# Linear attention as a pipeline over 128 tokens, and transposes by transposing DMA transfers, in a two-layer macaron block

## The chip, the cores and the metric

The kernel runs as one program on all eight cores of one Trainium2 chip. Each core computes one of the eight sequences of the batch, with no traffic between cores. The metric is the device time of the slowest core, in microseconds (us). TensorE (PE) multiplies, VectorE (DVE), ScalarE (ACT) and GpSimd (POOL) work elementwise, SyncE (SP) only issues transfers.

## What is computed

```python
x = x + 0.5 * ffn0(layernorm(x))          # x: [2048, 1024] per core
x = x + linear_attention(layernorm(x))    # 16 heads of 64, causal
x = x + 0.5 * ffn0(layernorm(x))
x = x + 0.5 * ffn1(layernorm(x))
x = x + softmax_attention(layernorm(x))   # one head of 1024, not causal
x = x + 0.5 * ffn1(layernorm(x))
# ffn: (silu(x @ Wg.T) * (x @ Wu.T)) @ Wd.T, 3072 hidden, int weights / 127
# linear attention: q, k = softplus(.) + 1e-6; per token t
#   kv += k_t v_t^T; z += k_t; out_t = (q_t kv) / (q_t z + 1e-6); then Wo
```

## The kernel before

x stays in SBUF in float32 (R), as 16 tiles of 128 tokens. Each layer norm has statistics on DVE (`dve_stats`), 1/sqrt on ACT (`act_rs`), and the normalised tile in bfloat16 from DVE (`dve_apply`, two buffers XNK in turn). That tile must stand with its columns on the partitions for the matmuls that read it, in XT. A tile's turn is eight 128x128 transposes on PE against an identity (`pe_turn`) into one PSUM bank and one copy PSUM to XT on ACT (`act_xev`). Six norms give 96 turns, numbered n = 0 to 95.

The stages follow one another on each engine in the order in which the program writes them: FFN, linear attention (`pe_l0`, `act_l0`, `dve_l0`), FFN, FFN, softmax attention (`pe_l1` and so on), FFN. An FFN is 96 units (gate and up, 16 matmuls of 512 columns) and 64 down products of 12 matmuls, on three pairs of PSUM banks. Its turns stand between the units of the first and the last quarter.

**Linear attention** goes in four blocks of 512 tokens. First q and k for the block, channels on partitions (16 groups of 8 matmuls, then exp, min, ln, and add/max on ACT and DVE), and v. Then, tile by tile (t = 0 to 15): eight transposes of k on PE (L363) and a copy on ACT to KTK; three groups of heads, (0, 1, 2), (3, 4, 5), (6, 7) in pairs, each with scores (`scores`, L277), the causal mask on DVE (`mask`, L767), `heads` (L293 to L300: state times q, masked scores times v, and the new state terms), `norm` and `sadd` on DVE; eight transposes of the normalised output OTK on PE (L390) and a copy to OT; and in the next tile the output projection `wo` (L266), whose sum `res` adds to R.

**Softmax attention**, tile by tile (i = 0 to 15): scores of 128 against 2048 tokens (L486), row maximum on DVE (L892), exp on ACT (L653) to PP, 16 transposes of PP on PE (L504) with one copy on ACT and one on DVE to PTB, and for i below 12 two groups of the next block's q (L450) into the banks P2 that the product with v (`pv`, L474) also uses, one tile later.

POOL issues the weight transfers, SP issues the loads of x, one bias, and the stores of y.

Of the kernel before, what the change touches and what calls it, by code (L numbers as in the profile page):

```python
# [31 lines left out]
HB = (18432, 0, 0, 24576)  # L32

WQ, WK, WV, WO = 24576, 32768, 40960, 0
QT, KT, V65, KTK, AM, OTK, SBD = 8192, 12288, 16384, 20544, 21568, 22336, 50176
OT = (23360, 49152)

MQ, WV1, QP, WKT, VT, WQT = 0, 43008, 8192, 16384, 24576, 8192
BV, PTB, PP = 6144, 43008, 45056

XNK, TMP = 51216, 53264

# [6 lines left out]

GROUPS = ((0, 1, 2), (3, 4, 5), (6, 7))  # L50

# [7 lines left out]
        "p_q", "a_ex", "v_mn", "a_ln", "v_sp", "p_v", "a_v", "p_kt", "a_kt", "p_a", "v_mask",  # L59
        "p_os", "v_den", "v_rd", "v_norm", "v_sadd", "a_sb", "p_ot", "a_ot", "p_wo", "v_wo",  # L60

        "p_v1", "v_v1", "p_m", "a_m", "p_wuc", "v_wuc", "v_ub", "p_q1", "v_q1", "p_r", "v_rt",
        "p_s", "v_mx", "v_mm", "v_mt", "v_bi", "a_p", "p_t6", "p_t7", "a_pt", "v_pt", "p_pv",
# [3 lines left out]
def build():  # L67
    nc = bass.Bass("TRN2", target_bir_lowering=False)
    ctx = contextlib.ExitStack()
    S = {n: ctx.enter_context(nc.semaphore(n)) for n in SEMS}  # L70
    SX = [ctx.enter_context(nc.semaphore(f"d_x{i}")) for i in range(NTL)]
# [57 lines left out]

    def ffn_order():  # L130
# [32 lines left out]

    def ffn_freed(e, f, use):

        if use < 3:
            if f == 2:
                e.wait_ge(S["v_res"], 128 + use - 2)
            return
        w = ORDER[use - 3]  # L170
        if len(w) == 3:
            e.wait_ge(S["v_h"], 96 * f + NUNIT[w])
        else:
            e.wait_ge(S["v_res"], 64 * f + 16 * w[0] + w[1] + 1)

    def hid(f, g, h, b):

        return HB[f] + (h * 2048 + b * 512 if g < 3 else (b % 2) * 3072 + h * 512)

    def turned_after(f, g, h, b):  # L180

        if g == 0 and f in (0, 3) and b < 3 and h >= 2:
            return 16 * FLN[f] + 4 * b + 2 + h
        if g == 3 and f < 3 and b and 2 <= h < (6 if b < 3 else 4):
            return 16 * (FLN[f] + 1) + 4 * b - 6 + h
        if f == 1 and g == 0 and b == 0 and h < 2:
            return 16 * 2 + 14 + h
        if f == 2 and g == 0 and 1 <= 6 * b + h <= 6:
            return 16 * 3 + 9 + 6 * b + h
        return None  # L190
# [11 lines left out]
    def late_bank(f, n):  # L202
        return 7 if n // 16 == 2 else 6 + n % 2

    def pe_ffn(e, f, last):
        p = FLN[f]
# [5 lines left out]
        if f == 1:  # L212
            e.wait_ge(S["v_mask"], 48)
            e.wait_ge(S["v_norm"], 48)
            e.wait_ge(S["v_sadd"], 48)
        for use, w in enumerate(ORDER):
            pr = PAIR[(FSTART[f] + use) % 3]
            g = w[0]
            ffn_freed(e, f, use)
            if len(w) == 3:  # L220
                h, b = w[1], w[2]
                k = 24 * f + 6 * g + h
                c = GU[f] + (k % 6) * 2048
                e.wait_ge(S[f"gu{k % 6}"], 16 * (k // 6 + 1))
                if f == 3 and use == 2:
                    e.wait_ge(S["v_r1"], 16)
                if g == 0 and h == 0:
                    e.wait_ge(S["x_ev"], 16 * p + 4 * b + 4)
                for dc in range(8):
                    m = e.matmul(pr[:, 0:512], u(c + dc * 128, 128),  # L230
                                 XT[:, dc * T + b * 512:dc * T + b * 512 + 512],
                                 start=dc == 0, stop=dc == 7)
                m.then_inc(S["p_gate"], 1)
                for dc in range(8):
                    m = e.matmul(pr[:, 512:1024], u(c + 1024 + dc * 128, 128),  # L235
                                 XT[:, dc * T + b * 512:dc * T + b * 512 + 512],
                                 start=dc == 0, stop=dc == 7)
                m.then_inc(S["p_u"], 1)
                n = turned_after(f, g, h, b)
                if n == 46:  # L240
                    e.wait_ge(S["a_ot"], 16)
                elif n is not None:
                    e.wait_ge(S["x_ev"], n if n == 47 else n - 1)
                if n is not None:
                    pe_turn(e, n, late_bank(f, n))
# [12 lines left out]
    ROT6 = (2, 3, 4, 5, 0, 1)  # L258

    def pe_l0(e):  # L260
        def wo(t, half):
            e.wait_ge(S["a_ot"], t + 1)
            if t or half:
                e.wait_ge(S["v_wo"], 2 * t + half)
            for ec in range(8):
                m = e.matmul(bank(6), u(OT[t % 2] + ec * 128, 128),  # L266
# [3 lines left out]
        def scores(t, g):  # L270
            m3, c = 3 * t + g, t % 4
            e.wait_ge(S["v_mask"], m3)
            for k, pr in enumerate(GROUPS[g]):
                for par in range(2):
                    q = slice(64 * par, 64 * par + 64)
                    o = pr * 512 + c * 128
                    m = e.matmul(P0[:, par * 512 + k * 128:par * 512 + k * 128 + 128],  # L277
                                 U[q, KT + o:KT + o + 128], U[q, QT + o:QT + o + 128],
                                 start=True, stop=True)
            m.then_inc(S["p_a"], 1)  # L280

        def heads(t, g):
            m3, c = 3 * t + g, t % 4
            e.wait_ge(S["v_mask"], m3 + 1)
            e.wait_ge(S["a_kt"], t + 1)
            e.wait_ge(S["a_sb"], 2 * t)
            if m3 >= 2:
                e.wait_ge(S["v_norm"], m3 - 1)
                e.wait_ge(S["v_sadd"], m3 - 1)
            ob, sb_ = 2 + m3 % 2, 4 + m3 % 2  # L290
            for k, pr in enumerate(GROUPS[g]):
                v = V65 + c * 1040 + pr * 130
                e.matmul(bank(ob)[:, k * 130:k * 130 + 130],  # L293
                         u(QT + pr * 512 + c * 128, 128), u(SBD + pr * 130, 130),
                         start=True, stop=False, skip_group_check=True)
                for par in range(2):
                    e.matmul(bank(ob)[:, k * 130 + par * 65:k * 130 + par * 65 + 65],
                             u(AM + par * 384 + k * 128, 128), u(v + par * 65, 65),
                             start=False, stop=par == 1, skip_group_check=True)
                m = e.matmul(bank(sb_)[:, k * 130:k * 130 + 130], u(KTK + pr * 128, 128),  # L300
                             u(v, 130), start=True, stop=True)
            m.then_inc(S["p_os"], 1)

        for j in range(4):
            for g in range(24):
                b = ROT6[g % 6]
                if g < 6:
                    if j == 0:
                        e.wait_ge(S["v_res"], 62 + g // 2)
                    elif g < 2:  # L310
                        e.wait_ge(S["v_norm"], 12 * j)
                    elif g < 4:
                        e.wait_ge(S["v_sadd"], 12 * j)
                    else:
                        e.wait_ge(S["v_mask"], 12 * j)
                elif g < 22:
                    e.wait_ge(S["v_sp"], 16 * j + g - 5)
                else:
                    e.wait_ge(S["a_v"], 8 * j + g - 21)
# [750 lines left out]
```

## Time and profile before

| | before |
|---|---|
| median of 3 runs (lowest, highest) | 2926.5 us (2926.18, 3339.39) |
| the profiled execution | 2925.51 us |
| its span on the slowest core | 2923.9 us |
| spans of the other cores | 2920.3 us and more |
| PE / DVE / ACT / POOL busy | 2753.0 / 1106.2 / 622.8 / 71.7 us |
| mean granted TensorE clock | 0.968 |

The stages of the span, by the first PE instruction of each: the first FFN to 547.3 us, linear attention to 995.2, two FFNs to 2002, softmax attention to 2412.5 (its tile loop from 2109.9), the last FFN to the end. The clock is given as a share of full speed, 2.4 GHz; its other level is 1.2 GHz. In a timeline a row is an instruction or a run of equal ones, and a bracket at the end gives the time the engine had been idle and who released it. The difference of two starts is what a group costs when nothing stalls; the printed duration holds some 0.16 us of pipeline more.

### The profile page before, as it was taken

How to read it: one execution, taken by the hardware profiler on the slowest of the kernel's cores; microseconds unless marked ns; L12 is line 12 of the kernel's file. 1: busy time of each engine (PE TensorE's matmuls, PEld its weight loads, DVE VectorE, ACT ScalarE, POOL GpSimd, SP SyncE). 2: the span in 40 equal slices, each digit the busy share in tenths (PEclk: the TensorE clock that was granted, in tenths of full speed). 3: DMA queues.
4: the chain of work that ended last, by engine and by line, in shares of the span. 5: the costliest groups of instructions: out<-in, count | busy, mean ns of one | idle time of the engine just before them, and what ended most of it. 6: DMA issues, size and time to landing. Idle time of an engine off the chain costs nothing.

```text
span 2923.9 us, 37796 instructions; the slowest of 8 cores (2920.3 to 2923.9 us)
## 1 busy us (share of the span) xinstructions
PE 2753.0 (94%) x14216; PEld 1297.5 (44%) x14216; DVE 1106.2 (38%) x1703; ACT 622.8 (21%) x1090; POOL 71.7 (2%) x125
## 2 busy tenths in 40 slices
PE   6999999968768799999999999999999999999999
PEld 2444444434434344444444444444444444444444
DVE  4323235654554422323442231355244442313233
ACT  3210103424424211010331101032122223010110
POOL 0000000000000000000000000000000000000000
PEclk9999999978878799999999999999999999999999
DMA  7241430100003022122032415300000030422122
GB/s 182 44 73 22 80 50 16 29 1 1 1 1 65 1 44 44 22 51 37 2 65 44 73 24 85 63 4 1 1 1 1 1 63 3 65 38 43 29 51 87
DMA packets 35422, 110.04 MB, mean 38 GB/s; under 512 B 2736, under 2 KB 2864, under 8 KB 35248
## 3 DMA queue, kind: packets, MB, share of 16 engines
q0 software_dynamic: 30064, 90.19, 18.9%
q1 hardware_dynamic: 5184, 17.44, 1.7%
q8 instruction: 121, 1.98, 0.3%
q14 instruction: 53, 0.43, 0.1%
HBM read 189.41 MB, written 8.39 MB: 68 GB/s over the span
## 4 chain that ended last, share of the span: by engine, by line
PE 91%; DVE 4%; issue 2%; DMA 1%; ACT 1%; SPq 0%; DVEq 0%; ACTq 0%; POOLq 0%
PE P L230 22%; PE P L235 22%; PE P L252 22%; PE P L474 4%; PE P L486 4%; PE P L330 4%; PE P L266 3%; PE P L450 2%; PE P L338 2%; PE P L409 2%; PE P L198 1%; DMA R<-x 1%; PE P L428 1%; DVE SM L680 1%; DVE SF L798 1%
## 5 line engine op out<-in xcount | busy, mean ns | idle before, releaser
L230 PE MATMUL P<-XT,U 128*128 128x512 bf16 x3072 | 728.7, 380 | 15.2 <-ACT XT L541 8.9
L235 PE MATMUL P<-XT,U 128*128 128x512 bf16 x3072 | 726.6, 379 | 0.0
L252 PE MATMUL P<-U 128*128 128x512 bf16 x3072 | 667.6, 379 | 0.0
L726 DVE TENSOR_TENSOR U<-U,P 128x512 bf16<-128x512 bf16 x384 | 263.9, 687 | 1010.2 <-PE P L235 977.4
L562 ACT ACTIVATE U<-P 128x512 bf16<-128x512 f32 x384 | 229.2, 597 | 1527.4 <-PE P L230 1527.2
L235 PEld LDWEIGHTS P<-XT,U 128*128 128x128 bf16 x3072 | 301.0, 98 | 363.7 <-issue 2.2
L252 PEld LDWEIGHTS P<-U 128*128 128x128 bf16 x3072 | 300.6, 98 | 362.5
L230 PEld LDWEIGHTS P<-XT,U 128*128 128x128 bf16 x3072 | 298.3, 98 | 366.4 <-issue 20.5
L712 DVE SCALAR_TENSOR_TENSOR R<-P,R 128x1024 f32<-128x1024 f32 x256 | 312.7, 1221 | 313.4 <-PE P L252 313.4
L680 DVE BATCH_NORM_STATS2 SM<-R 128x6 f32<-128x512 f32 x192 | 123.1, 683 | 16.4 <-DMA R<-x 10.6
L541 ACT ACTIVATE XT<-P 128x1024 bf16<-128x1024 bf16 x96 | 97.8, 1023 | 147.4 <-PE P L198 147.4
L330 PE MATMUL P<-XT,U 128*128 128x512 bf16 x512 | 118.6, 389 | 0.0
L474 PE MATMUL P<-U 128*128 128x512 bf16 x512 | 114.8, 383 | 2.9 <-ACT U L661 2.9
L486 PE MATMUL P<-XT,U 128*128 128x512 bf16 x512 | 113.1, 379 | 3.4 <-DVE U L863 3.4
L956 POOL DMA_DIRECT2D U<-gu_h x96 | 51.6, 539 | 2069.2 <-PE P L235 1158.5
L266 PE MATMUL P<-U 128*128 128x512 bf16 x256 | 79.7, 468 | 4.1 <-ACT U L627 1.4
L198 PE MATMUL P<-IDN,U 128*128 128x128 bf16 x768 | 59.7, 223 | 24.1 <-DVE U L693 24.1
L693 DVE TENSOR_SCALAR U<-R,SM 128x1024 bf16<-128x1024 f32 x96 | 77.3, 808 | 7.1 <-ACT SM L536 6.7
L474 PEld LDWEIGHTS P<-U 128*128 128x128 bf16 x512 | 50.5, 99 | 64.4 <-issue 5.3
L767 DVE TENSOR_TENSOR U<-P,MSK 128x768 bf16<-128x768 f32 (+1 forms) x48 | 41.6, 866 | 98.9 <-PE P L277 98.9
L486 PEld LDWEIGHTS P<-XT,U 128*128 128x128 bf16 x512 | 49.6, 98 | 63.6 <-issue 4.8
L330 PEld LDWEIGHTS P<-XT,U 128*128 128x128 bf16 x512 | 50.7, 100 | 59.7 <-issue 5.0
(84 smaller groups left out, 1282.2 us busy)
## 6 DMA issues: line engine op xcount, KB each, us to landing
U<-gu_h POOLq DMA_DIRECT2D x96, 512.0 KB, 6.1
U<-dn_h POOLq DMA_DIRECT2D x16, 1536.0 KB, 12.7
R<-x SPq DMA_DIRECT2D x16, 512.0 KB, 18.1
y<-R SPq DMA_DIRECT2D x16, 512.0 KB, 2.7
U<-wv_h POOLq DMA_DIRECT2D x2, 2048.0 KB, 26.0
U<-wk_h POOLq DMA_DIRECT2D x1, 2048.0 KB, 26.6
U<-wq_h POOLq DMA_DIRECT2D x1, 2048.0 KB, 24.8
U<-wo_h POOLq DMA_DIRECT2D x1, 2048.0 KB, 15.1
```

What stands on the lines that cost most here:

```text
L230: m = e.matmul(pr[:, 0:512], u(c + dc * 128, 128), XT[:, dc * T + b * 512:dc * T + b * 512 + 512], start=dc == 0, stop=dc == 7)
L235: m = e.matmul(pr[:, 512:1024], u(c + 1024 + dc * 128, 128), XT[:, dc * T + b * 512:dc * T + b * 512 + 512], start=dc == 0, stop=dc == 7)
L252: m = e.matmul(pr[:, half * 512:half * 512 + 512], u(hid(f, g, h, b) + (i % 4) * 128, 128), u(WD[f] + h * 1024 + half * 512, 512), start=h ...
L266: m = e.matmul(bank(6), u(OT[t % 2] + ec * 128, 128), u(WO + ec * 1024 + half * 512, 512), start=ec == 0, stop=ec == 7)
L330: m = e.matmul(bank(b), u(w + dc * 1024, 128), XT[:, dc * T + j * 512:dc * T + j * 512 + 512], start=dc == 0, stop=dc == 7)
L474: m = e.matmul(P2[:, half * 512:half * 512 + 512], u(PTB + sc * 128, 128), u(VT + sc * 1024 + half * 512, 512), start=sc == 0, stop=sc == 15)
L486: m = e.matmul(bank(b), u(QP + (j % 2) * 4096 + ec * 512 + c * 128, 128), XT[:, ec * T + b * 512:ec * T + b * 512 + 512], start=ec == 0, s ...
L541: e.activation(ap3(XT, 8 * T, i * 128, [[T, 8], [1, 128]]), bank16(b).rearrange("p (c n) -> p c n", c=8), AF.Copy).then_inc(S["x_ev"], 1)
L562: e.activation(u(TMP + (un % 3) * 512, 512), pr[:, 0:512], AF.Silu, scale=INV127).then_inc(S["a_silu"], 1)
L680: m = e.bn_stats(sm(b + 6 * h, 6), R[:, i * D + h * 512:i * D + h * 512 + 512])
L712: e.scalar_tensor_tensor(rt, pr[:, 0:1024], S_DOWN, rt, op0=ALU.mult, op1=ALU.add).then_inc(S["v_res"], 1)
L726: e.tensor_tensor(u(hid(f, g, h, b), 512), u(TMP + (un % 3) * 512, 512), pr[:, 512:1024], op=ALU.mult).then_inc(S["v_h"], 1)
```

## The change

1. All turns but the first 16 leave PE and ACT. SP issues a transposing transfer (`dma_start_transpose`, 128 x 1024 bfloat16, 256 KB, SBUF to SBUF) from XNK straight to XT, once the old contents of XT are no longer read and the fourth turn before has landed. `dve_apply` now waits until the turn before the last has landed.
2. Linear attention is one pipeline over the tiles. q and k are made with tokens on partitions, like v; k needs no transposing back. Per tile, SP issues four transposing transfers: the layer norm's turn of tile t - 2, k and q of tile t + 1, OTK of tile t. The groups of tile t stand between the projections of tile t + 1. The masked scores AM have two buffers, projections and `wo` share three banks in turn.
3. Tile 15's groups stand between the first three units of the FFN that follows.
4. In softmax attention one transposing transfer of 128 x 2048 (512 KB) replaces the 16 transposes and both copies; PTB has two buffers; q of the next block goes to banks 6 and 7. The last FFN's first unit stands ahead of `pv(15)`; SP issues turns 80 to 83 ahead of the last of these transfers.
5. Hidden buffers, the order of the loads of wq and wk, and the points where the second FFN's first weights are loaded are moved to fit.

```diff
+    def x_there(e, n):
+        if n < 16:
+            e.wait_ge(S["x_ev"], n + 1)
+        else:
+            e.wait_ge(XD[n % 4], 16 * (n // 4 - 3))
...
+        for t in range(15):
+            proj("k0", t + 1)
+            scores(t, 0)
+            proj("k1", t + 1)
+            heads(t, 0)
+            scores(t, 1)
+            if t:
+                wo("o0", t - 1)
+            proj("q0", t + 1)
+            heads(t, 1)
+            scores(t, 2)
+            proj("q1", t + 1)
+            if t:
+                wo("o1", t - 1)
+            heads(t, 2)
+            proj("v0", t + 1)
+            proj("v1", t + 1)
...
-        if n >= 2 and (n < 80 or n >= 94):
-            e.wait_ge(S["p_xt"], min(n - 1, 80))
+        if 2 <= n < 18:
+            e.wait_ge(S["p_xt"], n - 1)
+        elif n >= 94:
+            x_there(e, n - 16)
+        elif 18 <= n < 80:
+            x_there(e, n - 2)
...
+        for i, kind in enumerate(("k0", "k1", "q0", "q1")):
+            mn(kind, 0)
+            dve_apply(e, 28 + i)
+            fin(kind, 0)
...
+        turns(16, 32)
+        for t in range(-1, 16):
+            if t >= 2:
+                turns(32 + t - 2, 32 + t - 1)
+            if t < 15:
+                turn_kq(t + 1)
+            if t >= 0:
+                e.wait_ge(S["v_norm"], 3 * t + 3)
+                if t >= 2:
+                    e.wait_ge(S["p_wo"], 2 * t - 2)
+                e.dma_start_transpose(ap3(U, UW, OT + (t % 2) * 1024, [[128, 8], [1, 128]]),
+                                      u(OTK, 1024)).then_inc(S["d_ot"], 16)
...
+        for i in range(NTL):
+            if i == 15:
+                turns(80, 84)
+            e.wait_ge(S["a_p"], 4 * i + 4)
+            if i >= 2:
+                e.wait_ge(S["p_pv"], i - 1)
+            e.dma_start_transpose(ap3(U, UW, PTB[i % 2], [[128, 16], [1, 128]]),
+                                  u(PP, 2048)).then_inc(S["d_pt"], 16)
```

**PE in linear attention.** Before, the part of a tile (t with t mod 4 = 2) from the scores of its second group on: L293 to L300 are `heads`, L277 `scores`, L198 a turn, L390 the transposes of OTK, L363 those of the next k.

```order
L277 MATMUL P<-U 128x128 x6
L266 MATMUL P<-U 128x512 x8
L293 MATMUL P<-U 128x130
...
L277 MATMUL P<-U 128x128 x4
L198 MATMUL P<-IDN,U 128x128 x8
L293 MATMUL P<-U 128x130
...
L390 MATMUL P<-IDN,U 128x128 x8
L363 MATMUL P<-IDN,U 128x128 x8
```

After the change, one pass of the loop over tiles: L338 is `proj`, L365 `scores`, L385 to L394 `heads`, L349 `wo`.

```order
L365 MATMUL P<-U 128x128 x6
L338 MATMUL P<-U,XT 128x512 x8
L385 MATMUL P<-U 128x130
...
L365 MATMUL P<-U 128x128 x6
L349 MATMUL P<-U 128x512 x8
L338 MATMUL P<-U,XT 128x512 x8
...
L365 MATMUL P<-U 128x128 x4
L338 MATMUL P<-U,XT 128x512 x8
L349 MATMUL P<-U 128x512 x8
...
L338 MATMUL P<-U,XT 128x512 x24
```

Between each `scores` and its `heads` there now stand 8 or 16 matmuls of 512 columns, and no transposes stand on PE.

**PE at the end of softmax attention.** Before: L486 scores, L474 `pv`, L504 transposes of PP, L198 four turns, L230 and L235 the first gate and up.

```order
L486 MATMUL P<-XT,U 128x512 x32
L474 MATMUL P<-U 128x512 x32
L504 MATMUL P<-IDN,U 128x128 x16
L198 MATMUL P<-IDN,U 128x128 x32
L474 MATMUL P<-U 128x512 x32
L230 MATMUL P<-XT,U 128x512 x8
L235 MATMUL P<-XT,U 128x512 x8
```

After: L524 scores, L512 `pv`, L252 and L261 gate and up.

```order
L524 MATMUL P<-XT,U 128x512 x32
L512 MATMUL P<-U 128x512 x32
L252 MATMUL P<-XT,U 128x512 x8
L261 MATMUL P<-XT,U 128x512 x8
L512 MATMUL P<-U 128x512 x32
L252 MATMUL P<-XT,U 128x512 x8
L261 MATMUL P<-XT,U 128x512 x8
```

The first unit moved ahead of the last `pv`, in the place of the transposes and turns.

**SP.** Before, it had only the loads and stores. After, in a pass of linear attention, L1077 is the layer norm's turn, L1086 k, L1091 q, L1110 OTK; at the end L1124 is the transfer of PP.

```order
L1077 DMA_TRANSPOSE XT<-U 128x8x128
L1086 DMA_TRANSPOSE U<-U 128x8x128
L1091 DMA_TRANSPOSE U<-U 128x8x128
L1110 DMA_TRANSPOSE U<-U 128x8x128
...
L1124 DMA_TRANSPOSE U<-U 128x16x128 x15
L1077 DMA_TRANSPOSE XT<-U 128x8x128 x4
L1124 DMA_TRANSPOSE U<-U 128x16x128
```

All transposing transfers stand on this one queue, in this order.

## Rows read from the trace of the kernel before

**Rows 1.** Windows: stretch, us, busy of PE, PEld, DVE, ACT, POOL, granted clock, DMA share, GB/s
```profile
547.00:995.00 448.00, 334.80 (x2210) 174.31 (x2209) 233.08 (x521) 168.60 (x279) 4.43 (x8) 0.81 0.07 12
1500.00:2002.00 502.00, 502.00 (x2423) 231.52 (x2421) 176.56 (x222) 90.52 (x151) 14.34 (x24) 1.00 0.28 46
2110.00:2419.00 309.00, 290.79 (x1536) 139.15 (x1534) 137.46 (x265) 74.14 (x182) 4.04 (x7) 0.99 0.09 16
```
**Rows 2.** Timeline of PE, linear attention, one tile: start, duration, engine, line, operation, [idle]
```profile
735.16 1.01 PE L363 MATMUL P<-IDN,U 128*128 128x128 bf16 x8 [1.32 <-ACT U L627]
736.54 3.29 PE L266 MATMUL P<-U 128*128 128x512 bf16 x8
...
740.28 0.34 PE L277 MATMUL P<-U 64*128 64x128 bf16 x6
740.77 1.89 PE L266 MATMUL P<-U 128*128 128x512 bf16 x8
742.50 0.22 PE L293 MATMUL P<-U 128*128 128x130 bf16 x1
...
743.12 0.28 PE L277 MATMUL P<-U 64*128 64x128 bf16 x4
743.34 0.62 PE L198 MATMUL P<-IDN,U 128*128 128x128 bf16 x8
745.39 0.22 PE L293 MATMUL P<-U 128*128 128x130 bf16 x1 [1.43 <-DVE U L767]
...
749.40 1.01 PE L390 MATMUL P<-IDN,U 128*128 128x128 bf16 x8 [3.50 <-DVE U L785]
```
**Rows 3.** Timeline of PE, softmax attention, its first scores, one tile, its end
```profile
2109.88 7.07 PE L486 MATMUL P<-XT,U 128*128 128x512 bf16 x32
...
2153.68 7.07 PE L474 MATMUL P<-U 128*128 128x512 bf16 x32
2160.59 1.06 PE L504 MATMUL P<-IDN,U 128*128 128x128 bf16 x16
2162.30 3.61 PE L450 MATMUL P<-XT,U 128*128 128x512 bf16 x16 [0.66 <-DVE R L885]
2165.75 7.07 PE L486 MATMUL P<-XT,U 128*128 128x512 bf16 x32
...
2412.48 1.89 PE L230 MATMUL P<-XT,U 128*128 128x512 bf16 x8
```
**Rows 4.** Timeline of PE, a turn in the second FFN
```profile
1443.44 0.61 PE L198 MATMUL P<-IDN,U 128*128 128x128 bf16 x8
1443.88 1.89 PE L230 MATMUL P<-XT,U 128*128 128x512 bf16 x8
```
**Rows 5.** Groups by line, whole span: busy, mean ns | idle before and its releasers
```profile
L230 PE MATMUL P<-XT,U 128*128 128x512 bf16 x3072 | 728.7, 380 | 15.2 <-ACT XT L541 8.9 <-DMA U<-gu_h 6.4
```
**Rows 6.** Groups by shape in linear attention, DVE
```profile
L753 DVE SCALAR_TENSOR_TENSOR U<-U,P 128x512 bf16<-128x512 bf16 x64 | 43.7, 688 | 13.3 <-ACT U L592 13.3
...
L767 DVE TENSOR_TENSOR U<-P,MSK 128x768 bf16<-128x768 f32 x32 | 30.6, 958 | 97.2 <-PE P L277 97.2
```
**Rows 7.** DMA issues: queue, operation, count, KB each, median us to landing
```profile
R<-x SPq DMA_DIRECT2D x16, 512.0 KB, 18.1
y<-R SPq DMA_DIRECT2D x16, 512.0 KB, 2.7
U<-bv_h SPq DMA_DIRECT2D x1, 512.0 KB, 8.1
IDN<-identb SPq DMA_DIRECT2D x1, 32.0 KB, 1.8
```
**Rows 8.** Timeline of DVE, the start of linear attention
```profile
552.74 1.54 DVE L693 TENSOR_SCALAR U<-R,SM 128x1024 bf16<-128x1024 f32 x2
```
**Rows 9.** Timeline, softmax attention: last maximum on DVE, last exp on ACT of one tile
```profile
2308.23 0.69 DVE L892 TENSOR_REDUCE SM<-P 128x1 f32<-128x512 f32 x1 [1.03 <-PE P L486]
...
2312.32 0.69 ACT L653 ACTIVATE U<-P,SM 128x512 bf16<-128x512 f32 x1
```

More of the change, by code:

```diff
@@ L221, in pe_ffn @@
                 h, b = w[1], w[2]
[L222 to L238, printed above, removed]
+                pe_gate(e, f, use, w)
+                pe_up(e, f, use, w)
                 n = turned_after(f, g, h, b)
[L240 to L243, printed above, removed]
                 if n is not None:
-                    pe_turn(e, n, late_bank(f, n))
+                    e.wait_ge(S["x_ev"], n - 1)
+                    pe_turn(e, n, turn_bank(n))
             else:
@@ L837, in dve_l0 @@
-        res(15, 0)
-        res(15, 1)
-        e.wait_ge(S["v_wo"], 32)
-        dve_stats(e, 32 + 15)
-        dve_apply(e, 32 + 15)
+        for i, kind in enumerate(("k0", "k1", "q0", "q1")):
+            mn(kind, 0)
+            dve_apply(e, 28 + i)
+            fin(kind, 0)
+        for t in range(15):
+            mask(t, 0)
+            mn("k0", t + 1)
+            if t >= 2:
+                dve_apply(e, 32 + t - 2)
+            den(t, 0)
+            fin("k0", t + 1)
+            mask(t, 1)
+            rec(t, 0)
+            mn("k1", t + 1)
+            norm(t, 0)
+            sadd(t, 0)
+            if t:
+                res("o0", t - 1)
+            fin("k1", t + 1)
+            den(t, 1)
+            mn("q0", t + 1)
+            mask(t, 2)
+            rec(t, 1)
+            norm(t, 1)
+            sadd(t, 1)
+            fin("q0", t + 1)
+            mn("q1", t + 1)
+            den(t, 2)
+            rec(t, 2)
+            fin("q1", t + 1)
+            norm(t, 2)
+            sadd(t, 2)
+            if t:
+                res("o1", t - 1)
+                stats(t - 1)
@@ new lines, in dve_l0 @@
+        mask(15, 0)
+        dve_apply(e, 45)
+        den(15, 0)
+        dve_mult(e, 1, 0, ORDER[0])
+        mask(15, 1)
+        rec(15, 0)
+        norm(15, 0)
+        res("o0", 14)
+        den(15, 1)
+        mask(15, 2)
+        rec(15, 1)
+        norm(15, 1)
+        dve_mult(e, 1, 1, ORDER[1])
+        res("o1", 14)
+        den(15, 2)
+        rec(15, 2)
+        norm(15, 2)
+        stats(14)
+        dve_mult(e, 1, 2, ORDER[2])
+        dve_apply(e, 46)
+        res("o0", 15)
+        res("o1", 15)
@@ L941, in pool_group @@
         l = f // 2
-        for h in range(6):
+        for h in range(2 if f == 1 and g == 0 else 0, 6):
             k = 24 * f + 6 * g + h
```

657 lines of the change are left out of this document (334 added, 323 removed).

## Prediction

> **What bounds the kernel now.** I read the page's table of engines first. PE is busy for 94% of the span and DVE for 38%, so time can only come from work that PE stops doing or from PE's idle time. The windows say where the idle time is [rows 1]. In the third FFN PE is busy for all of the stretch at full clock, 1.00. In linear attention it is busy for 334.8 of 448 us, at a granted clock of 0.81. In softmax attention it is busy for 290.8 of 309 us. These two attention stages are where waits can be removed.
>
> The timeline of one tile of linear attention shows why [rows 2]. From one L363 to the next L390 it takes 14.2 us, and PE stops ahead of L363 (1.32 us, the copy to OT), ahead of the last `heads` (1.43 us for the mask) and ahead of L390 (3.50 us for the normalised output). The chain is projection, mask, product, norm, transpose, copy, with one tile in hand at a time. Behind such stops the clock is at its lower level: the first `wo` prints 3.29 us, the second, after steady work, 1.89. Counted over the stage a tile costs 448/16 = 28.0 us.
>
> In softmax attention a tile shows the scores and the product with v at 6.9 us each, 16 transposes, then 0.66 us of idle time for the banks P2 that the last product holds [rows 3]. The whole loop, from 2109.88 to 2412.48, is 302.6 us.
>
> **Turns.** One costs 1443.88 - 1443.44 = 0.44 us of PE [rows 4]; there are 96. 16 stay, 20 lie in linear attention and 4 in the loop of softmax attention, both counted below. The other 56 give 56 x 0.44 = 24.6 us. The gates also waited 8.9 us for a turn's copy to XT [rows 5]; I leave 1.3 of it to the very first unit, whose turns stay on PE, so 7.6 us go. A turn by transfer must land before its block is read. In an FFN the last four tiles are needed 18 units, over 60 us, later, so this price is hidden unless a transfer takes over ten us.
>
> **Linear attention, PE alone.** Eight matmuls of 512 columns take 742.50 - 740.77 = 1.73 us. Six scores take 0.49 us, four 0.22, `heads` of three pairs 743.12 - 742.50 = 0.62 [rows 2], of two pairs by proportion 0.41. A pass of the new loop has six projections and two `wo` (13.84), scores 0.49 + 0.49 + 0.22 = 1.20, heads 0.62 + 0.62 + 0.41 = 1.65: 16.7 us, without transposes.
>
> Does it wait? The mask takes 0.96 us [rows 6]; 8 matmuls (1.73 us) stand between scores and heads, which was enough for no idle time ahead of the heads at 742.50 [rows 2]. The tight place is q. The last q projection ends 11.1 us into a pass; its exp, min, ln and add/max (the add/max, L753, is the longest at 0.69 us [rows 6]) stand in DVE's order behind the third group's first two small operations, so they wait for heads that end at 13.2, and are done at about 14.5. The next tile's scores want the transposed q at 16.7 + 1.7 = 18.4. The transfer has 3.9 us, from issue to landing. k has 8 us or more, and OTK, wanted by the first `wo` of the next pass, 6.
>
> **The unknown: a transposing transfer of 256 KB.** No row shows one. From SP's queue 32 KB land in 1.8 us, a store of 512 KB out of SBUF in 2.7, the bias spread over all partitions in 8.1, and x in 18.1 [rows 7]. The last are 16 transfers queued behind one another, which is not this case. So the ends are 1.8 and 8.1 us. It is nearest to the store (SP, SBUF source, nothing queued), but must write pieces of a row instead of rows, so I take 4.0 us for 256 KB and 6.0 for the 512 KB of PP. Trainium skill, "DMA: Bandwidth & Descriptors", section "Latency and other measured facts": a transposing transfer reached 261 GB/s in one kernel. That would be 1.0 us for the data, about 3.0 with the fixed 2 us that the same page gives for a transfer from GpSimd, and the sum below would be an estimated 2688 us instead of 2693.
>
> **Start.** Tile 10's turn is normalised at 552.74 + 0.77 = 553.5 [rows 8]. Now `dve_apply` of tile 12 stands ahead of the first `fin` on DVE and waits for that turn to land (557.5), tile 14 for tile 12 (558.3 + 4.0 = 562.3), tile 15 and the last q follow (565.6), whose transfer lands at 569.6. Behind these waits are all of DVE's work on q and k and, by the three banks in turn, PE's v and next k. Scores stand 1.7 us into a pass, so the passes begin at 567.9, 20.6 us after the stage's start, where PE's own work is 10.4.
>
> 15 passes at 16.7, plus 0.1 for q and 0.3 for thin margins (the last q projection is let go by the `fin` of k with nothing to spare), are 15 x 17.1 = 256.5. Tile 15's groups and four `wo` add 1.20 + 1.65 + 6.92 = 9.8; the FFN units between them cover its chain. Their first weights (512 KB each) are asked for 12.7 us ahead, more than the 8.1 us of the bias [rows 7]. Stage: 20.6 + 256.5 + 9.8 = 286.9 instead of 447.9: 161.0 us less.
>
> **Softmax attention.** 16 tiles of 6.91 + 6.90 (221.0) and 12 pairs of q groups at 2165.75 - 2162.30 = 3.45 (41.4) are 262.4 instead of 302.6, 40.2 less [rows 3]. The transfer of PP is issued when exp ends, some 5 us after the scores' end (the last maximum starts at 2308.23, the last exp ends at 2313.0 [rows 9]), and is wanted 13.8 us after it, by the product behind the next scores: 8.8 us of cover, 12.3 where q stands between. At the end it has pv(14) and one unit, 10.4 us, for 5 + 6.0: 0.8 lost. 39.4 less.
>
> **Sum**, against the profiled execution's 2925.5 us (1.0 below the median): 2925.5 - 24.6 - 7.6 - 161.0 - 39.4 = 2692.9. I predict **2693 us**.
>
> **Rivals.**
>
> *Slow transfers make SP's queue the bound (slower).* A pass needs four, so if they go one after another at 8.1 us [rows 7] it takes 32.4 us. Stage: 20.6 + 3 x 4.1 + 486 + 9.8 = 529, 81 over before. PP at 16.2 us cannot overlap exp, as PP has one buffer: 19.3 us a tile, 6 over the loop before, and the end waits for four turns and PP, 38 more. Less the 32 us of turns and copies: about 3018 us. It decides from some 7.5 us a transfer. For it: no row shows a transpose, and all stand on one queue; against it: the store's 2.7. Trainium skill, "VectorE: DVE Perf Modes", section "The three transpose paths", gives 1309 ns for one 128x128 block by DMA. If eight blocks cost eight times that, 10.5 us, the time would be an estimated 3260 us; if most of it is fixed, it agrees with 4 us. No row here decides.
>
> *Transfers of about 6 us that overlap.* Then q is 2.1 us late in each pass, 30 us, the start costs 6 more, the last PP 3: 2732 us. If they go one after another, a pass is 24 us: 15 x 6.9 + 6 + 8, about 2810.
>
> *DVE becomes the bound.* Its 233 us of the stage [rows 1] are kept, 14.6 us in a pass of 16.7, with waits on ACT and PE in a fixed order. At 2 us lost a pass, 30 less the 6 already counted: 2717. If PE's clock falls at each stop, two groups a pass cost 1.4 us more (3.29 against 1.89 [rows 2]): 42 more, 2759. For it: 0.81 in this stage now. Against: the third FFN and softmax attention hold 0.99 and more, the latter with stops of 0.66 us [rows 1, 3].
>
> *Little changes:* transfers of some 7 us in turn, whose passes give nothing back, leave it within 2%.
>
> **Chances.** The forecast (2668 to 2712) 0.50; DVE or the clock 0.13; transfers of 5 to 7 us 0.17; near no change 0.05; slow transfers 0.15. The range reaches over the first three, 2665 to 2860, and leaves the last two out. A measurement of this kernel tells about 2% (59 us) from no change: faster 0.80, same 0.05, slower 0.15.
>
> **What would show it.** Transfer landing times in the list of DMA issues (4 and 6 us); a granted clock near 1.00 in linear attention; a pass of 17.1 us from scores to scores; idle time of scores put down to q's transfer near 0.1 us a pass; no idle time ahead of L512; first scores 22 us into the stage. It is wrong if landings are over 4 us where they queue, if `heads` wait for DVE, or if weight loads, sharing the DMA engines, stretch the turns of the FFNs to over ten us.

## The result, and the profile after

The changed kernel takes 0.933 of the time before, with a 95% interval of 0.931 to 0.935: 2729.8, 2734.4 and 2727.9 us in its three undisturbed runs, against 2926. (In two others, as in some of every kernel here, the cores of one die had a lower clock and the time was over 3000 us; such runs, and such cores in a trace, are left out everywhere below.) The profiled run took 2729.83 us, 195.7 less than the profiled 2925.51 before. The prediction was 2693.

The page of the changed kernel, engines:

```profile
PE 2630.6 (96%) x12803; PEld 1210.7 (44%) x13056; DVE 1084.6 (40%) x1681; ACT 506.5 (19%) x964; POOL 71.0 (3%) x125
```

This trace lacks 253 records of matmuls (12803 beside 13056 weight loads), so PE was busier than the line says. Core 1 of the same run has all 13056: there PE is busy for 2640.2 of 2725.7 us. Against 2753.0 of 2923.9 before, PE lost 113 us of busy time and, from 170.9 to 85.5, as much as 85 us of idle time. Windows of the changed kernel (columns as in [rows 1]): linear attention, and the softmax loop with some 3 us of what follows.

```profile
543.00:849.00 306.00, 266.47 (x1756) 129.83 (x1787) 217.02 (x507) 124.38 (x225) 4.21 (x8) 0.96 0.43 74
...
1950.00:2233.00 283.00, 270.08 (x1223) 121.88 (x1246) 127.77 (x248) 54.48 (x161) 4.03 (x7) 0.98 0.32 54
```

Beside [rows 1]: linear attention went from 448 us at a granted clock of 0.81 to 306 at 0.96, the softmax loop from 302.6 (2109.88 to 2412.48 in [rows 3]) to 276.6 without the FFN unit that now stands in it. The new cost stands in the column of the DMA share: 0.07 to 0.43 in the one, 0.09 to 0.32 in the other. One pass of linear attention, from scores to scores (timeline of PE, changed kernel, against [rows 2]):

```profile
599.78 0.34 PE L365 MATMUL P<-U 64*128 64x128 bf16 x6
...
607.53 1.89 PE L338 MATMUL P<-U,XT 128*128 128x512 bf16 x8 [0.47 <-DVE U L790]
...
616.85 0.34 PE L365 MATMUL P<-U 64*128 64x128 bf16 x6
```

A pass is 616.85 - 599.78 = 17.07 us, and the only idle time of size in it is the 0.47 us that the last q projection waits for a bank. In this pass scores don't wait for q, and `heads` don't wait for DVE; over the stage `heads` waited for DVE twice, 1.8 us in all, both in the first pass. What went otherwise than forecast is in the list of PE's waits of the changed kernel (total, times, longest), which answers to the waits in [rows 2, 3, 5]:

```profile
PE P L365 <- DMA U<-U: 19.0, 2, 16.3
PE P L338 <- DVE U L790: 10.7, 15, 4.0
PE P L252 <- DMA XT<-U: 8.3, 1, 8.3
...
PE P L524 <- DVE U L926: 3.4, 3, 1.1
```

Two single waits, 16.3 and 8.3 us, carry most of the miss; both are for transposing transfers. The first stands at tile 15, where the next FFN begins. PE there:

```profile
820.18 1.89 PE L252 MATMUL P<-XT,U 128*128 128x512 bf16 x8 [1.97 <-ACT U L629]
838.37 0.51 PE L365 MATMUL P<-U 64*128 64x128 bf16 x6 [16.31 <-DMA U<-U]
...
855.84 3.61 PE L349 MATMUL P<-U 128*128 128x512 bf16 x16 [1.29 <-DMA U<-U]
859.29 1.89 PE L252 MATMUL P<-XT,U 128*128 128x512 bf16 x8
```

SP's queue at the same time (L1086 is k, L1091 q, L1110 OTK; the duration is that of the issuing instruction), and POOL's, in the changed kernel:

```profile
810.53 13.15 SPq L1086 DMA_TRANSPOSE U<-U  x1
823.83 9.92 SPq L1091 DMA_TRANSPOSE U<-U  x1
833.89 3.14 SPq L1110 DMA_TRANSPOSE U<-U  x1
```
```profile
805.73 1.08 POOL L1047 DMA_DIRECT2D U<-gu_h  x2 [262.34 <-PE P L338]
806.79 1.08 POOL L1019 DMA_DIRECT2D U<-gu_h  x2
813.20 1.07 POOL L1019 DMA_DIRECT2D U<-gu_h  x2 [5.33 <-PE P L338]
818.77 0.83 POOL L1028 DMA_DIRECT2D U<-dn_h  x1 [4.50 <-PE P L338]
```

POOL asks for four blocks of gate and up weights from 805.73 on. k's transfer is asked for 4.8 us later, at 810.53, while these are on their way; two more blocks follow at 813.20 and the down weights (1.5 MB) at 818.77. SP's instruction doesn't come back for 13.15 us, and q's stands behind it. The scores go at 838.37, 838.37 - 823.83 = 14.5 us after q's issue began. In an undisturbed pass the same issue takes 1.23 us, as the median in the next view shows.

The transfers' own figures, by line in the changed kernel (issue in ns, least, median, longest; then landing): k's, and PP's of 512 KB. They answer to [rows 7].

```profile
L1086 SPq DMA_TRANSPOSE U<-U x16: 1232/1233/13146, 561.4 to 810.5; - x16
DMA to landing us min/median/max: 3.0/3.1/26.7
```
```profile
L1124 SPq DMA_TRANSPOSE U<-U x16: 1317/1824/4278, 1961.1 to 2215.2; - x16
DMA to landing us min/median/max: 4.3/4.3/6.3
```

In the median a transposing transfer is faster than forecast, 3.1 us for 256 KB (3.3 for q's) and 4.3 for 512; the longest takes 26.7.

The second wait is at the end of the softmax loop, where the last FFN's loads begin: the four turns, SP's L1077, stand ahead of PP's last transfer, L1124, and POOL asks for two blocks of weights just after the first of them.

```profile
2202.25 12.81 SPq L1077 DMA_TRANSPOSE XT<-U  x4
2215.21 2.17 SPq L1124 DMA_TRANSPOSE U<-U  x1
```
```profile
2202.66 1.06 POOL L1019 DMA_DIRECT2D U<-gu_h  x2 [47.26 <-PE P L524]
```
```profile
2217.34 3.57 PE L252 MATMUL P<-XT,U 128*128 128x512 bf16 x8 [8.31 <-DMA XT<-U]
2220.70 2.31 PE L261 MATMUL P<-XT,U 128*128 128x512 bf16 x8
2223.06 6.86 PE L512 MATMUL P<-U 128*128 128x512 bf16 x31
```

Both times the first matmuls behind the stop ran at the lower level of the clock: the gate group behind 8.31 us of idle time took 2220.70 - 2217.34 = 3.36 us instead of 1.73. The granted clock is 0.71 in the window from 820 to 849 us and 0.83 from 2200 to 2230, against 0.99 from 566 to 820. On the eight cores the two stops are 15.9 to 22.1 us and 5.8 to 8.3 us; the profiled core has one of the shortest of the first kind and the longest of the second.

### The profile page after: what moved, and what is told of

The parts are those of the page before. It is cut to its first block, busy times and chain, and to the rows that moved or that the text cites. A ratio compares the mean times of both kernels' runs of the same rounds, so it can differ in the third digit from the quotient of the medians.

```text
span 2728.3 us, 35429 instructions; the slowest of 8 cores (2718.8 to 2728.3 us)
## 1 busy us (share of the span) xinstructions
PE 2630.6 (96%) x12803; PEld 1210.7 (44%) x13056; DVE 1084.6 (40%) x1681; ACT 506.5 (19%) x964; POOL 71.0 (3%) x125
## 4 chain that ended last, share of the span: by engine, by line
PE 90%; DVE 4%; DMA 3%; issue 2%; SPq 1%; DVEq 0%; POOLq 0%
PE P L261 23%; PE P L252 23%; PE P L292 23%; PE P L338 5%; PE P L524 4%; PE P L512 4%; PE P L489 2%; PE P L453 2%; PE P L349 1%; PE P L468 1%; DVE SM L703 1%; DMA R<-x 1%; DMA U<-U 1%; DMA XT<-U 1%; DVE R L748 1%
## 5 line engine op out<-in xcount | busy, mean ns | idle before, releaser
L252 PE MATMUL P<-XT,U 128*128 128x512 bf16 x3007 | 726.9, 382 | 20.2 <-DMA XT<-U 8.3
L261 PE MATMUL P<-XT,U 128*128 128x512 bf16 x3012 | 724.1, 381 | 3.1
L292 PE MATMUL P<-U 128*128 128x512 bf16 x3011 | 664.1, 379 | 3.2
L252 PEld LDWEIGHTS P<-XT,U 128*128 128x128 bf16 x3072 | 301.2, 98 | 381.4 <-issue 26.0
L261 PEld LDWEIGHTS P<-XT,U 128*128 128x128 bf16 x3072 | 301.4, 98 | 366.1 <-issue 6.9
L338 PE MATMUL P<-U,XT 128*128 128x512 bf16 x751 | 176.6, 384 | 14.2 <-DVE U L790 10.7
L338 PEld LDWEIGHTS P<-U,XT 128*128 128x128 bf16 x768 | 71.7, 98 | 101.3 <-issue 25.7
L524 PE MATMUL P<-XT,U 128*128 128x512 bf16 x501 | 112.4, 379 | 4.0 <-DVE U L926 3.4
L512 PE MATMUL P<-U 128*128 128x512 bf16 x500 | 112.0, 379 | 0.6
L524 PEld LDWEIGHTS P<-XT,U 128*128 128x128 bf16 x512 | 49.8, 98 | 64.3 <-issue 4.8
L512 PEld LDWEIGHTS P<-U 128*128 128x128 bf16 x512 | 50.1, 98 | 60.4
L681 ACT ACTIVATE U<-P,SM 128x512 bf16<-128x512 f32 x64 | 43.1, 685 | 118.4 <-DVE SM L941 80.8
L349 PE MATMUL P<-U 128*128 128x512 bf16 x241 | 57.3, 379 | 3.6 <-issue 2.2
L489 PE MATMUL P<-XT,U 128*128 128x512 bf16 x252 | 58.7, 387 | 0.2
## 6 DMA issues: line engine op xcount, KB each, us to landing
U<-dn_h POOLq DMA_DIRECT2D x16, 1536.0 KB, 13.9
R<-x SPq DMA_DIRECT2D x16, 512.0 KB, 18.8
```

Of the source, the lines that this page charges most:

```text
L252: m = e.matmul(ffn_pair(f, use)[:, 0:512], u(c + dc * 128, 128), XT[:, dc * T + b * 512:dc * T + b * 512 + 512], start=dc == 0, stop=dc == 7)
L261: m = e.matmul(ffn_pair(f, use)[:, 512:1024], u(c + dc * 128, 128), XT[:, dc * T + b * 512:dc * T + b * 512 + 512], start=dc == 0, stop=dc ...
L292: m = e.matmul(pr[:, half * 512:half * 512 + 512], u(hid(f, g, h, b) + (i % 4) * 128, 128), u(WD[f] + h * 1024 + half * 512, 512), start=h ...
L338: m = e.matmul(bank(step_bank(kind, t)), XT[:, dc * T + t * 128:dc * T + t * 128 + 128], u(w + dc * 1024 + half * 512, 512), start=dc == 0 ...
L349: m = e.matmul(bank(step_bank(kind, t)), u(OT + (t % 2) * 1024 + ec * 128, 128), u(WO + ec * 1024 + half * 512, 512), start=ec == 0, stop= ...
L489: m = e.matmul(dst, u(MQ + dc * 1024 + g * 128, 128), XT[:, dc * T + j * 512:dc * T + j * 512 + 512], start=dc == 0, stop=dc == 7)
```

## The experiments

Two theories of the two stops. W: the weight loads that POOL starts at that moment slow the transposing transfers and, as SP issues in order, hold the ones behind. Q: SP's queue alone is too long there, whatever else moves. Spans of the eight cores differ by up to 10 us from one another, so small gains are also given as the mean over the cores: 2723.7 us for the changed kernel (its other runs 2723.4 and 2722.8). The intervals of the first three ratios below overlap that of the changed kernel, 0.931 to 0.935, so what these edits gave rests on the mean of the cores and on the traces.

**Hold the second FFN's weights until tile 15 is through.**

```diff
             elif f == 1:
-                e.wait_ge(S["p_q"], 62 if h < 4 else 64)
+                e.wait_ge(S["p_q"], 64)
+                e.wait_ge(S["p_a"], 46)
...
         elif f == 1:
-            e.wait_ge(S["p_v"], 32)
+            e.wait_ge(S["p_wo"], 32)
```

> The changed kernel, with one edit: four of the second FFN's six first gate/up loads and its down load are asked for only after tile 15's scores (before: as soon as their space is free, while k and q of tile 15 are being transposed). Theory W (weight transfers in flight stretch the transposing transfers: SP spent 13.15 and 9.92 us on the two of tile 15, 1.23 us on others): the 16.3 us wait ahead of tile 15's scores falls to under 3 us, SP's issues of k and q of tile 15 to under 4 us, the time by 12 to 17 us (about 2714). Rival S (the stall is the pipeline's own: the end of the passes, banks or the order on SP's queue): the wait stays near 16 us and the time within 3 us of the changed kernel's.

2721.28 us, ratio 0.928 (0.922 to 0.933), some 7 us over the 2714 expected; the mean of the cores is 2711.2, 12.5 less and inside the expected 12 to 17. PE in this kernel, at tile 15's scores and at the `wo` behind it, and SP's issue of k of tile 15 (q's is the same):

```profile
825.02 0.34 PE L365 MATMUL P<-U 64*128 64x128 bf16 x6
...
842.98 6.46 PE L349 MATMUL P<-U 128*128 128x512 bf16 x16 [3.77 <-DMA U<-U]
```
```profile
813.55 1.22 SPq L1087 DMA_TRANSPOSE U<-U  x1
```

The queue holds the same transfers in the same order, and each issue is back to 1.22 us. W holds at tile 15, and on every core the stop ahead of its scores is gone but for 0.6 us at most. A part came back ahead of `wo`, as the held loads now go out while OTK is on its way: 3.77 us of stop on this core (3.4 to 6.0 on the eight), and two groups that print 6.46 us instead of 3.61. The edit held four of the six blocks and the down weights together, so it doesn't tell which of them did the harm.

**Hold the last FFN's loads until the turns and PP have landed.**

```diff
             elif f == 3:
                 e.wait_ge(S["p_s"], 64)
+                x_there(e, 83)
...
             x_there(e, 81)
+            e.wait_ge(S["d_pt"], 256)
```

> The changed kernel, with one edit: the last FFN's loads of gate/up 4 and 5 wait until turn 83 has landed, its down load until the last transfer of PP has. Theory W: the four turns 80 to 83, which took 12.8 us of SP, take 4 x 1.23 = 5 us, land before pv(14) ends, and the 8.3 us wait of the first gate goes with the slow clock behind it (about 2.4 us): 2717 to 2720 us. Rival T (four transfers in a row are that slow by themselves): the wait stays over 5 us and the time moves by less than 3 us.

2725.13 us, ratio 0.930 (0.925 to 0.934); mean of the cores 2717.9, 5.8 less. SP and PE at the end of the loop in this kernel:

```profile
2206.72 5.99 SPq L1079 DMA_TRANSPOSE XT<-U  x4
```
```profile
2214.94 1.89 PE L252 MATMUL P<-XT,U 128*128 128x512 bf16 x8 [1.45 <-DMA XT<-U]
```

Four turns issue in 5.99 us instead of 12.81, the stop falls from 8.31 to 1.45, and the gate group behind it is at full clock. The mechanism is the expected one; the total is 5 us over the upper end of what was expected, 2720. The expectation had been worked out from the profiled core's stop of 8.31 us, the longest of the eight, whose mean is 6.6: less was to be had than that. On the slowest core of this run tile 15, which the edit doesn't touch, waited 23.1 us.

**Move the last four norms and turns of the start into the first two passes.**

```diff
-        turns(16, 32)
+        turns(16, 28)
         for t in range(-1, 16):
             if t >= 2:
                 turns(32 + t - 2, 32 + t - 1)
+            elif t >= 0:
+                turns(28 + 2 * t, 30 + 2 * t)
```

(and the same on DVE: no `dve_apply(e, 28 + i)` ahead of the loop, two in each of the first two passes.)

> The changed kernel, with one edit: the norms of tiles 12 to 15 and their transposing transfers are moved from ahead of the first q and k results into passes 0 and 1. Theory L (the start is long because DVE waits for landings ahead of fin): first scores come 15 to 16.5 us into linear attention instead of 23.1, the time falls by 6 to 8 us. Rival E (the chain exp, min, ln, add/max and three banks set the start): under 3 us less.

2724.51 us, ratio 0.934 (0.923 to 0.945); mean of the cores 2717.2, 6.5 less. The start of the stage in the changed kernel, then in this one:

```profile
542.94 1.89 PE L338 MATMUL P<-U,XT 128*128 128x512 bf16 x8
...
554.59 8.75 PE L338 MATMUL P<-U,XT 128*128 128x512 bf16 x32 [4.01 <-DVE U L790]
566.03 0.51 PE L365 MATMUL P<-U 64*128 64x128 bf16 x6 [2.69 <-DMA U<-U]
```
```profile
538.28 1.89 PE L338 MATMUL P<-U,XT 128*128 128x512 bf16 x8
...
547.38 7.14 PE L338 MATMUL P<-U,XT 128*128 128x512 bf16 x32 [1.45 <-DVE U L790]
555.46 0.34 PE L365 MATMUL P<-U 64*128 64x128 bf16 x6 [0.94 <-DMA U<-U]
```

First scores stand 555.46 - 538.28 = 17.2 us into the stage instead of 566.03 - 542.94 = 23.1, a little behind the 15 to 16.5 expected. The chain norm, transfer, norm of the prediction is there, but it is not all of it. In the changed kernel DVE finishes the last q at 560.4 us, 17.5 into the stage; q's transfer is issued only at 562.74, as SP issues in order and the turn of tile 15 and k stand ahead of it. In the new kernel the last q is finished 13.9 us into the stage and issued at once. So some 3.6 of the 5.9 us come from DVE's waits and 2.3 from the order of SP's queue. At this place SP's order of issue has a price even where no issue is held, which theory Q names, but a small one.

**All three together.**

> All three edits of the runs beside it in one kernel. If they are independent the gains add: 12 to 17, 8 to 11 and 6 to 8 us, so 2695 to 2703 us, a ratio to the kernel before of 0.921 to 0.924. If two of them remove the same wait, or the delayed weights are late for their own units, it stays over 2710 us.

2703.48 us in the median of its runs (2700.56 profiled), just over the expected 2695 to 2703, ratio 0.924 (0.918 to 0.929); mean of the cores 2696.1, 27.6 less than the changed kernel, where the three alone gave 12.5 + 5.8 + 6.5 = 24.8. The gains add. PE's waits for transfers are down to:

```profile
PE P L349 <- DMA U<-U: 4.9, 1, 4.9
...
PE P L365 <- DMA U<-U: 0.9, 1, 0.9
```

**One more transfer in each pass.** A copy of q's transfer into a free buffer, ahead of the real one, with no weight load near: how are transfers on SP's queue added up?

```diff
+            if t:
+                if t > 1:
+                    e.wait_ge(S["d_ex"], 16 * (t - 1))
+                e.dma_start_transpose(ap3(U, UW, 23072, [[128, 8], [1, 128]]),
+                                      u(QTK + s, 1024)).then_inc(S["d_ex"], 16)
             e.dma_start_transpose(ap3(U, UW, QT + s, [[128, 8], [1, 128]]),
                                   u(QTK + s, 1024)).then_inc(S["d_qt"], 16)
```

> The changed kernel, with one more transposing transfer of 256 KB to unused space on SP's queue ahead of each q transfer of tiles 1 to 15. Theory Q (a q transfer has some 3.9 us from issue to landing, and one more in front adds 1.3 us to its 3.3): scores wait 0.6 to 1.0 us a pass for q, passes go from 17.0 to 17.6 to 18.0 us, 9 to 15 us in all. Rival D (the passes are set by DVE, PE waits elsewhere anyway): passes stay at 17.0 us. Rival P (transfers of one queue land one after another, 3.1 us each): q lands over 6 us after the first is issued, passes of 19 us and more.

2752.08 us, ratio 0.939 (0.933 to 0.944); mean of the cores 2746.5, 22.8 more, where 9 to 15 were expected. A pass in this kernel, PE, then SP's issues of the extra one (L1094) and the real one (L1096):

```profile
655.75 0.34 PE L365 MATMUL P<-U 64*128 64x128 bf16 x6 [1.07 <-DMA U<-U]
...
673.82 0.34 PE L365 MATMUL P<-U 64*128 64x128 bf16 x6 [1.09 <-DMA U<-U]
```
```profile
668.93 1.23 SPq L1094 DMA_TRANSPOSE U<-U  x1
670.21 1.34 SPq L1096 DMA_TRANSPOSE U<-U  x1
```

The real transfer goes out 670.21 - 668.93 = 1.28 us later and still lands 3.4 us after its issue in the median (3.3 in the changed kernel), and the scores wait 1.07 us: two transfers in a quiet queue overlap and cost an issue each, not a landing each. A pass is 18.07 us. From the first scores to where tile 15's would stand the 15 passes take 274.4 us on this core instead of 256.0, 18.4 more; 15.9 of that are the waits of the scores of tiles 1 to 14. Tile 15 adds some 2.4 (its stop, mean over the cores, is 21.2 us against 18.8). That leaves some 2 us of the 22.8 that I can't place. The step of q's margin stands, but the margin in the changed kernel is small: about 1.28 - 1.07 = 0.2 us, if the extra transfer delays only the issue.

**Weight loads in the middle of linear attention.** 20 more loads of 256 KB on POOL's queue, two in flight, from pass 5 on, into free buffers.

```diff
+        e.wait_ge(S["p_q"], 24)
+        for r in range(20):
+            if r >= 2:
+                e.wait_ge(S[("d_ex0", "d_ex1")[r % 2]], 16 * (r // 2))
+            e.dma_start(out=u((23072, 49152)[r % 2], 1024), in_=gu_h[0][r, :, 0:1024],
+                        max_dma_last_dim=8192).then_inc(S[("d_ex0", "d_ex1")[r % 2]], 16)
```

> The changed kernel, with twenty more loads of weights (each 512 KB read, 256 KB written, at most two in flight) to unused space on POOL's queue from pass 5 of linear attention on, where no weights were in flight. Theory W (weight loads stretch transposing transfers): during them SP's issues take 3 to 10 us instead of 1.23, the scores wait for q in each such pass, and the time rises by 10 to 60 us. Rival N (only the end of the stage is slow, for a reason of its own): issues stay under 1.5 us and the time within 3 us of the changed kernel's.

2741.53 us, about 12 us more; in the mean of the cores 2731.3, 7.6 more, where 10 to 60 were expected. DMA issues in this kernel from 640 to 740 us (columns as in [rows 7]), and PE's waits around them:

```profile
U<-gu_h POOLq DMA_DIRECT2D x19, 256.0 KB, 5.8
U<-U SPq DMA_TRANSPOSE x15, 6.1
```
```profile
PE P L365 <- DMA U<-U: 10.4, 3, 5.3
```

The same transposing transfers that land in 3.1 to 3.3 us in the changed kernel's passes land in 6.1 in the median beside loads, where no FFN begins and SP's queue is as long as in any pass. This is the slower landing of W by itself, away from tile 15. The held issue is there only in part: SP's issues take 1.2 to 3.7 us, where 3 to 10 were expected. Two loads of 256 KB in flight don't bring back the 13.15 us that stood beside six loads of 512 KB and one of 1.5 MB.

**The softmax part alone, in the kernel before.** PP by one transposing transfer with two PTB, q's groups still in P2, the turns still on PE.

```diff
-            for sc in range(16):
-                m = e.transpose(bank16(6 + sc // 8)[:, (sc % 8) * 128:(sc % 8) * 128 + 128],
-                                u(PP + sc * 128, 128), IDN[:])
...
+            e.dma_start_transpose(ap3(U, UW, PTB[i % 2], [[128, 16], [1, 128]]),
+                                  u(PP, 2048)).then_inc(S["d_pt"], 16)
```

> The kernel before, with one part of the change alone: PP is transposed by one transfer of 512 KB, PTB has two buffers, and the 16 transposes and both copies go; q of the next block stays in the banks P2. By the sum of the prediction the 16 x 0.9 us of transposes and 4.9 us ahead of the first go, the wait for P2 (0.66 us in twelve tiles) stays: 18 to 25 us less, 2902 to 2908 us. If the transfer of 4.3 us landing were not hidden, the product with v would wait and the gain be under 10 us.

2919.85 us, ratio 0.995 (0.992 to 0.998): within 2% of no change, 6 us less where 18 to 25 were expected. PE in this kernel, beside [rows 3]:

```profile
2155.02 3.61 PE L451 MATMUL P<-XT,U 128*128 128x512 bf16 x16 [1.55 <-DVE R L871]
...
2398.56 8.73 PE L474 MATMUL P<-U 128*128 128x512 bf16 x32 [8.36 <-DMA U<-U]
```

The 16 transposes are gone, and the q groups now wait 1.55 us instead of 0.66 for the banks P2, since what stood between product and q had been cover for DVE's reading of the product. The last product waits 8.36 us for PP: it has only the four turns (L199) as cover. Over the loop the waits for P2 rose from 7.1 to 16.9 us, in 11 tiles each.

**The same with q in banks 6 and 7.** Is that wait what ate the gain? The edit has two parts: other banks on PE, and on DVE the copies of q moved ahead of the norm's statistics, as in the changed kernel.

```diff
-                qproj(j + 1, 2 * c, P2[:, 0:512])
-                qproj(j + 1, 2 * c + 1, P2[:, 512:1024])
+                qproj(j + 1, 2 * c, bank(6))
+                qproj(j + 1, 2 * c + 1, bank(7))
...
+            if j < 3:
+                qev(j + 1, 2 * c, bank(6))
+                qev(j + 1, 2 * c + 1, bank(7))
...
             if i:
                 e.wait_ge(S["v_r1"], i)
                 dve_stats(e, 80 + i - 1)
-            if j < 3:
-                qev(j + 1, 2 * c, P2[:, 0:512])
-                qev(j + 1, 2 * c + 1, P2[:, 512:1024])
```

> The same as the kernel before with PP moved by transfer alone (2918.5 us of span), and now q of the next block goes to banks 6 and 7 instead of P2, and is copied out ahead of the norm's statistics, as in the changed kernel. Theory B (the transposes' time went into a wait for the banks that the last product holds): PE's wait ahead of the q groups, 16.9 us in 11, is gone and nothing takes its place but the waits for the first block's q (3.4 us, there before): 2918.5 - 17 = about 2901 to 2904 us; the stop of 8.4 us ahead of the last product stays. Theory C (the tile loop is held by the chain maximum, exp, transfer, product, and PE only waits in another place): another wait of about 1.5 us a tile appears ahead of the product or the scores, and the time stays at 2915 to 2920 us.

2900.39 and 2901.01 us, some 18 less than without this edit, and with the transfer 25 less than before; the interval of the ratio, 0.987 (0.977 to 0.997), is wide and shows little more than the sign. The trace bears out theory B. Here are the product, the q groups and the next scores on core 2:

```profile
2160.79 7.07 PE L474 MATMUL P<-U 128*128 128x512 bf16 x31
2167.69 3.62 PE L451 MATMUL P<-XT,U 128*128 128x512 bf16 x16
2172.43 7.07 PE L486 MATMUL P<-XT,U 128*128 128x512 bf16 x31 [1.12 <-DVE U L847]
```

No wait of the q groups for the product's banks is left on this core: the 16.9 us are gone. What is left ahead of the scores are three waits of up to 1.12 us, 3.4 in all, as in the kernel before; the last product still waits, 6.8 us on this core. Which part of the edit gave how much wasn't separated.

**Hold two more blocks of weights.** The kernel of all three, whose gate and up blocks 4 and 5 of the second FFN also wait until OTK of tile 15 has landed (`e.wait_ge(S["d_ot"], 256)`). It leaves the total open between two bounds:

> The three edits together, and the second FFN's gate/up loads 4 and 5 also held until the last OTK transfer has landed (its first wo waited 4.9 us for that with the three edits). If those two loads stretched it, 2 to 4 us less than the three edits (2696 to 2699 us); if loads 2 and 3 did, or if 4 and 5 now come late for their units, no gain or up to 5 us more.

2694.35 and 2696.64 us, in the mean of the cores 2691.3, 4.8 less than with the three edits and a little more than the 2 to 4 expected. The wait ahead of `wo` fell from 4.9 to 1.3 us.

Once more, for an interval:

> The best kernel so far once more (start moved, weights held until tile 15's transfers have gone out, the last FFN's loads held until turns and PP have landed), for an interval of its ratio to the kernel before: 2692 to 2699 us, ratio 0.920 to 0.923. If the wait ahead of tile 15's scores came back on some core, it would be 2705 us or more.

2696.09 us, ratio 0.919 (0.913 to 0.925). This is the best version found: 33.7 us below the changed kernel's profiled run (33.3 in the mean of the cores), with the same arithmetic and the same transfers, only asked for in another order.

## Why the prediction was right, and where it was wrong

The direction was right, and most of the gain came where the prediction put it, in linear attention and the softmax loop. The sum missed by 37 us (232.6 forecast, 195.7 measured). The measured 2730 us lies outside the 2668 to 2712 that the forecast itself was given, with a chance of 0.50; it lies in the wide range, 2665 to 2860, only because that reached over two rivals. That it is next to the 2732 of the rival of transfers of 6 us is chance: q was not late in each pass, and the passes took what the forecast gave them. By stages, each measured from its first PE instruction to that of the next; linear attention ends at 859.29 us less the three units of 3.46 us that stand in it, 848.9, and the softmax loop at 2229.75 less its one, 2226.3:

| Stage | forecast | measured | where the difference lies |
|---|---|---|---|
| first FFN | -8.2 | -4.3 | the waits for copies |
| linear attention | -161.0 | -141.9 | tile 15 |
| the other turns of FFNs and v | -14.9 | -13.9 | |
| softmax loop | -39.4 | -26.0 | its end |
| last FFN | -9.1 | -9.4 | |

- **Turns at 0.44 us:** right in the stages without an attention loop.
- **Waits for copies, 7.6 us:** half right. In the last FFN 3.8 us went. In the first FFN the first down group begins where it began before (timelines of PE, before and after):

```profile
128.39 5.78 PE L252 MATMUL P<-U 128*128 128x512 bf16 x26
```
```profile
64.19 0.94 PE L234 MATMUL P<-IDN,U 128*128 128x128 bf16 x8 [2.00 <-DVE U L720]
...
128.54 5.78 PE L292 MATMUL P<-U 128*128 128x512 bf16 x26
```

  Copies no longer stop PE there, but norms do, 2.00 us at 64.19. I had counted the copies' waits as if nothing stood behind them.
- **A pass of 17.1 us, no idle time for q, DVE not the bound, clock near full:** right. 17.07 us measured in the pass shown, the others mostly 16.85 to 17.20; from the first scores to where tile 15's would stand the 15 passes took 256.0 us, with 2.0 for the gate's bank in it, against 256.5. The granted clock is 0.99 from 566 to 820 us; it fell behind the stops at the start (0.93 up to 566) and at tile 15, which makes 0.96 for the stage. The rival of DVE or the clock didn't occur.
- **Start:** 23.1 us to the first scores against 22.3, partly by luck. The chain over DVE is there (17.5 us to the last q, 18.3 forecast), and landing took 3.3 us instead of 4.0. But between them q's transfer waited 2.3 us for its place in SP's queue, which the prediction left out.
- **Tile 15, the step that failed.** I wrote that the FFN's units cover its chain and that the weights are asked for early enough for themselves. I did not ask what these loads do to k's and q's transfers. The price of 4.0 us for a transposing transfer was taken for every place. The wait of 16.3 us, 1.3 more for OTK, and an up group at the lower clock (842.20 - 838.81 = 3.4 us instead of 1.7) make 19.3, against a miss of 19.1.
- **The end of the softmax loop, the same step again.** I gave PP 5 + 6.0 us and lost 0.8. The four turns ahead of it took 12.81 us to issue beside the last FFN's loads. 8.3 us of stop, 2.3 of slow clock behind it, and 3.4 of waits for DVE's copy of the next block's q (three of them, with the same 3.4 us in the kernel before), which my sum of matmuls left out, less the 0.8: 13.2 of the 13.4.
- **Slow transfers as a rival** put its price on each pass. Weight loads that stretch transfers stood in the prediction only as a risk to the turns of the FFNs. There single landings did reach 10.4 and 23.7 us, over the ten named as a sign, but PE waited for none of them. The contention was paid for at two places, not in every pass, and cost some 30 us, where the rival had 3018 - 2693 = 325.

The size of a transfer was bounded well from the store's 2.7 us [rows 7]: 3.1 measured against the 4.0 assumed, 4.3 against 6.0. From the 261 GB/s of the Trainium skill, "DMA: Bandwidth & Descriptors", section "Latency and other measured facts", and the fixed 2 us of the same page, the prediction had an estimate of about 3.0 us for 256 KB; the trace agrees, with 3.1, where nothing else moves. In the Trainium skill, "VectorE: DVE Perf Modes", section "The three transpose paths", a block by DMA is 1309 ns. No run here has a single block, but eight more cost 4.3 - 3.1 = 1.2 us, 0.15 each. An estimate from these two sizes is 1.9 us fixed of the 3.1; eight blocks don't cost eight times one.

What stays open: why the issue is held. The runs show that loads on POOL's queue lengthen both SP's issue and the landing, not which resource they share. Splitting the down load into smaller ones, or issuing all transposing transfers from another engine, wasn't tried. How much of the softmax loop's gain is due to the FFN unit set ahead of the last product was not separated. And the largest gain, the 141.9 us in linear attention, comes from two things at once, the pipeline over the tiles and the transposes by transfer: no run has one without the other, so how much each gives is argued from the prediction's sums and not shown.

## What to carry to other kernels

Moving transposes from TensorE to transfers pays where a stage has a margin of a few microseconds and quiet queues; price a transfer for each place, by what else is asked for in that moment, and above all where one stage hands over to the next and its weights are fetched. Where a transfer is on the path, hold the large loads until it has gone out: here that was 12.5 us at one place and 5.8 at another for a few lines of waits. A queue that issues in order has a price by itself, too: at the start it was 2.3 us. And when an operation is taken off an engine, look for the wait that it was covering: in the softmax loop some 18 of 25 us came only with other banks and an earlier copy out of them.

## What the hardware showed that I had not expected

An issuing instruction of SP is not of fixed length. A transposing transfer of 256 KB takes SP 1.23 us in a quiet stretch, 1.2 to 3.7 us beside loads of 256 KB two in flight, and up to 13.15 us beside the FFN's loads of 512 KB and 1.5 MB (16.62 on another core of the same run); meanwhile everything behind it in SP's program stands. Landings go from 3.1 us to 6.1 beside the smaller loads and to 26.7 for k's at tile 15 (32.5 on core 1). In a quiet queue two such transfers overlap: a second one put ahead costs 1.07 us, less than an issue. The stop at tile 15 also differs between cores that run the same program, 15.9 to 22.1 us. That doesn't make a core slow: the slowest, core 0, had one of the shortest, 16.3. The core reached tile 15 late, at 822.1 us, where core 1 came at 816.1 and waited 22.1; both went on at 838.3 to 838.4.
